# Attention stages: value projection, masks and stores moved; values products issued for two steps at once

**Trace summary.** One profiled execution on the slowest core, in us unless ns is written; L12 is line 12 of the kernel. 1 busy time (PEld: TensorE's weight loads), 2 busy tenths in 40 slices (PEclk: granted clock), 3 DMA queues, 4 the chain that ended last, 5 costly groups with the idle time before them and its releaser, 6 DMA issues. The chain is left out here.

```text
span 2584.2 us, 38424 instructions
## 1 busy us (share of the span) xinstructions
PE 2016.3 (78%) x11814; PEld 1353.6 (52%) x11814; DVE 1755.0 (68%) x4099; ACT 1082.6 (42%) x1794; POOL 746.2 (29%) x668
## 2 busy tenths in 40 slices
PE   6899956997799953329939849999994788873788
PEld 3233335884233332318826739999994322242677
DVE  5777658776777754752344568888887598854775
ACT  3355530003355541113315237777773355540344
POOL 2200020002200012324412015555552354435424
PEclk9899987998799976659979969999997899996999
DMA  4333126006433200023350035545553523205962
GB/s 141 116 76 74 44 76 256 37 0 205 138 69 76 50 17 6 9 92 110 108 165 1 1 147 188 225 181 227 186 214 115 162 70 79 69 20 190 305 199 64
DMA packets 167484, 291.17 MB, mean 113 GB/s; under 512 B 43568, under 2 KB 134192, under 8 KB 160688
## 3 DMA queue, kind: packets, MB, share of 16 engines
q1 hardware_dynamic: 145792, 159.91, 20.6%
q0 software_dynamic: 21552, 129.58, 14.0%
HBM read 208.13 MB, written 74.19 MB: 109 GB/s over the span
## 5 line engine op out<-in xcount | busy, mean ns | idle before, releaser
L1231 PE MATMUL l2f_e_banks<-l2f_e_xT,l2f_e_w1p 128*128 128x256 f32 x2208 | 270.5, 284 | 1.8 <-DVE l2f_e_w1p L1404 1.8
L1231 PEld LDWEIGHTS l2f_e_banks<-l2f_e_xT,l2f_e_w1p 128*128 128x128 f32 x2208 | 268.3, 193 | 2.2 <-issue 2.2
L648 DVE CUSTOM_DVE_ANT_0 l1x_a_junk<-l1x_a_s,l1x_mb 128x512 bf16<-128x512 f32 x256 | 164.8, 689 | 62.2 <-PE l1x_a_s L545 62.1
L983 PE MATMUL l0f_e_po<-l0f_w_parts,l0f_x_parts 128*128 128x512 f32 x768 | 176.1, 392 | 39.2 <-DVEq L1002 39.2
L648 DVE CUSTOM_DVE_ANT_0 l0x_a_junk<-l0x_a_s,l0x_mb 128x512 bf16<-128x512 f32 x256 | 164.8, 688 | 59.1 <-PE l0x_a_s L545 59.1
L983 PEld LDWEIGHTS l0f_e_po<-l0f_w_parts,l0f_x_parts 128*128 128x128 f32 x768 | 145.4, 189 | 69.8 <-DVEq L1001 39.4
L652 DVE TENSOR_REDUCE l3x_a_maxes<-l3x_a_s 128x1 f32<-128x512 f32 x256 | 158.2, 681 | 34.0 <-PE l3x_a_s L545 34.0
L620 ACT ACTIVATE l1x_a_prob<-l1x_a_st 128x1024 f32<-128x1024 f32 x128 | 130.8, 1026 | 113.5 <-PE l1x_a_st L560 113.5
L620 ACT ACTIVATE l0x_a_prob<-l0x_a_st 128x1024 f32<-128x1024 f32 x128 | 130.8, 1026 | 112.5 <-PE l0x_a_st L560 112.5
L620 ACT ACTIVATE l3x_a_prob<-l3x_a_st 128x1024 f32<-128x1024 f32 x128 | 126.3, 1024 | 103.9 <-PE l3x_a_st L557 103.9
L1410 DVE TENSOR_TENSOR l2f_e_ht<-l2f_e_hidden,l2f_e_ht 128x256 fp32r<-128x256 f32 x184 | 163.4, 897 | 1.3 <-ACT l2f_e_ht L1292 0.5
(11 more groups left out here) (570 smaller groups left out, 4522.3 us busy)
## 6 DMA issues: line engine op xcount, KB each, us to landing
leaf_x<-l0f_e_zero SPq DMA_DIRECT2D x12, 1024.0 KB
l3f_t_xg<-leaf_x SPq DMA_DIRECT2D x21, 512.0 KB
leaf_y<-l3f_t_y SPq DMA_DIRECT2D x21, 512.0 KB, 3.8
l3f_t_table<-tleaf SPq DMA_DIRECT2D x3, 3080.0 KB, 13.2
l1f_w<-e1rows SPq DMA_DIRECT2D x8, 1024.0 KB, 5.0
norm<-back SPq DMA_DIRECT2D x16, 512.0 KB, 7.2
qk_parts<-l0x_p_parts POOLq DMA_DIRECT2D x16, 384.0 KB
l0x_qs<-qk_parts SPq DMA_DIRECT2D x96, 64.0 KB, 2.8
```

The source lines that it names most:

```text
L648: dve.tensor_tensor_reduce(out=junk[:, T % 2, :], in0=ps_s[:, T % SBANKS, :], in1=mb[:, (g // GROUPS * TPB if per_row else 0) + qt, :], sc ...
L983: mm = pe.matmul(po[:, t % BANKS, :], x_parts[:, xp, c, t * P:(t + 1) * P], w_parts[u][:, wp, c, :], start=n == 0 and c == 0, stop=n == le ...
L1231: mm = pe.matmul(ph[n][:, s % HB, 0:BW], w1p[:, wp, c, n, j, :], xT[u][:, xp, c, b * BW:(b + 1) * BW], start=i == 0 and c == 0, stop=i == ...
```

**Old kernel.**

| what | before |
|---|---|
| median of 3 runs | 2591.84 us (2587.21 to 2592.58) |
| time of the profiled execution | 2585.85 us |
| its span in the profile | 2584.2 us |
| TensorE busy | 2016.3 us (78%) |
| VectorE busy | 1755.0 us (68%) |
| ScalarE busy | 1082.6 us (42%) |
| GpSimd busy | 746.2 us (29%) |
| granted TensorE clock, mean | 0.895 |

**Reference program.**

```python
q = _split_heads(queries @ Wq + bq)      # queries: layernorm of x
k = _split_heads(keys @ Wk + bk)         # keys, values: ctx_1024
v = _split_heads(values @ Wv + bv)
scores = jnp.einsum('bhqd,bhkd->bhqk', q, k) * SCALE
scores = jnp.where(mask[None, None, :, :], scores, neg)
probs = jax.nn.softmax(scores, axis=-1)
ctx = jnp.einsum('bhqk,bhkd->bhqd', probs, v)
return ctx.transpose(0, 2, 1, 3).reshape(B, Sq, D) @ Wo + bo
```

**Patch.**

- V: bias removed from it; batch row 0's four V tiles are made at the end of the projecting stage, the other twelve in the core between the first 24 score tiles, copied by ScalarE. The bias goes through the output weights into the output's bias, once.
- The context of all four batch rows is fetched in the layernorm stage, into the `prob` buffers that the core uses later; the output weights too.
- Masks: l1x's are converted by GpSimd in layer 0's experts stage and stored to DRAM as bfloat16; l1x loads two batch rows' masks in its projecting stage and the others in the core. l0x's mask is converted at the start of its projecting stage.
- Stores: the projecting stage waits for the stored parts of batch row 0 alone; the core waits for the others where it loads them.
- The values products of two steps are issued together, in every second step.
- In layer 0's feed-forward block the low parts of x and of the first weights go from GpSimd in the router stage to VectorE at the start of the experts stage.

```diff
...
+RING = 3
+V_EARLY = 1
...
+class MaskTiles:
+    def __init__(self, st, k, mask, out=None):
+        self.k, self.mask, self.out = k, mask, out or [st.sb(f"mask_out{n}", [P, TPB, S], BF16) for n in range(2)]
+        self.raw = [st.sb(f"mask_raw{n}", [P, TPB, S], mask[0].dtype) for n in range(2)]
+        self.raw_loaded, self.stored = ([st.sem(f"mask_{x}{n}") for n in range(2)] for x in ("raw_loaded", "stored"))
+        self.made = st.sem("mask_made")
+    def load(self, sp, b):
+        for n in range(2):
+            if b:
+                sp.wait_ge(self.made, 2 * b - 1 + n)
+            sp.dma_start(self.raw[n][:], self.mask[n][b * S:(b + 1) * S].rearrange("(t p) c -> p t c", p=P)).then_inc(self.raw_loaded[n], DMA)
+    def store(self, sp, b):
+        for n in range(2):
+            sp.wait_ge(self.made, 2 * b + 1 + n)
+            sp.dma_start(self.k.mask_tiles[n, b], self.out[n][:]).then_inc(self.stored[n], DMA)
+    def make(self, pool, b):
+        for n in range(2):
+            pool.wait_ge(self.raw_loaded[n], DMA * (b + 1))
+            if b:
+                pool.wait_ge(self.stored[n], DMA * b)
+            pool.tensor_scalar(self.out[n][:, 0:TPB], self.raw[n][:], 0, MASKED, ALU.is_equal, ALU.mult).then_inc(self.made, 1)
+def value_tile(pe, ps, ctx, wv, b, t):
+    for c in range(DC):
+        mm = pe.matmul(ps, ctx(b)[:, c, t * P:(t + 1) * P], wv[:, c, :], start=c == 0, stop=c == DC - 1)
+    return mm
+def place_values(act, vp, ps, b, t):
+    return act.copy(vp[:, GROUPS * b:GROUPS * (b + 1), t, :, 0:HD], ps.rearrange("p (g i d) -> p g i d", g=GROUPS, i=GH))
...
+                if tiles:
+                    tiles.load(sp, 0)
+                if mask and not tiles:
+                    for b in range(2):
+                        for n in range(2):
+                            sp.dma_start(mb[n][:, TPB * b:TPB * (b + 1), :], k.mask_tiles[n, b]).then_inc(mask_loaded, DMA)
+                    sp.wait_ge(mask_loaded, 4 * DMA)
+                sp.wait_ge(parts_stored[0], 4 * DMA)
...
-                with pe.Fori(0, B) as b:
-                    def project(o):
-                        which, m = ORDER[o]
+                for b in range(B):
+                    for o, (which, m) in enumerate(ORDER):
                         pe.wait_ge(rest_done, 4 * b + o + 1)
                         for c in range(DC):
-                            rhs = ctxb[:, c, :] if which else k.XNT[:, c, bass.ds(b * S, S)]
-                            mm = pe.matmul(pj[:, o, :], w[:, which, c, m * P:(m + 1) * P], rhs,
-                                           start=c == 0, stop=c == DC - 1)
+                            rhs = ctx(b)[:, c, :] if which else k.XNT[:, c, b * S:(b + 1) * S]
+                            mm = pe.matmul(pj[:, o, :], w[:, which, c, m * P:(m + 1) * P], rhs, start=c == 0, stop=c == DC - 1)
                         mm.then_inc(proj_full, 1)
-                    pe.wait_ge(ctx_ready, b + 1)
-                    project(0)
-                    project(1)
-                    pe.wait_ge(v_evac, TPB * b + ONE)
-                    for t in range(TPB):
-                        for c in range(DC):
-                            mm = pe.matmul(pv[:, t, 0:D], ctxb[:, c, t * P:(t + 1) * P], w[:, 2, c, :],
-                                           start=c == 0, stop=c == DC - 1)
-                        mm.then_inc(v_full, 1)
-                    project(2)
-                    project(3)
+                for n in range(TPB * V_EARLY):
+                    if n >= 4:
+                        pe.wait_ge(v_evac, n - 3)
+                    value_tile(pe, pv[:, n % 4, 0:D], ctx, wv, n // TPB, n % TPB).then_inc(v_full, 1)
...
+                for n in range(TPB * V_EARLY):
+                    act.wait_ge(v_full, n + 1)
+                    place_values(act, vp, pv[:, n % 4, 0:D], n // TPB, n % TPB).then_inc(v_evac, 1)
...
+                if tiles:
+                    tiles.make(dve, 0)
...
-                        for t in range(TPB):
-                            dve.wait_ge(v_full, TPB * b + t + 1 + ONE)
-                            dve.tensor_tensor(vp[:, bass.ds(GROUPS * b, GROUPS), t, :, 0:HD],
-                                              pv[:, t, 0:D].rearrange("p (g i d) -> p g i d", g=GROUPS, i=GH),
-                                              bvb[:].rearrange("p (g i d) -> p g i d", g=GROUPS, i=GH), ALU.add).then_inc(v_evac, 1)
...
-                        if mask and per_row:
-                            convert(b)
-                if mask and not per_row:
-                    convert(0)
...
+                pool.wait_ge(ones_done, 2)
+                pool.tensor_copy(bvw[:], over(bvc[:], P)).then_inc(ones_done, 1)
+                for b in range(B):
+                    for o, (which, m) in enumerate(ORDER):
+                        pool.wait_ge(lo_done, 4 * b + o + 1 + ONE)
+                        dst = qk_dram[which, :, GROUPS * b + 2 * m:GROUPS * b + 2 * m + 2].rearrange("r g i d t -> (g i d) r t")
+                        pool.dma_start(dst, parts[b % 2][:, o, :, :]).then_inc(parts_stored[b], DMA)
+                    if b in (1, 2):
+                        pool.wait_ge(parts_stored[b - 1], 4 * DMA)
                         pool.sem_inc(parts_free, 1)
...
+                    if g % GROUPS == 0:
+                        sp.wait_ge(parts_stored[g // GROUPS], 4 * DMA)
...
+                    if per_row and g % GROUPS == 1 and GROUPS < g < 3 * GROUPS:
+                        load_mask(g // GROUPS + 1)
...
+                    if n == 0 and pair == 0:
+                        pe.wait_ge(v_evac, LATE)
+                        pe.wait_ge(bias_step, 1)
...
+                def late_values(n):
+                    if n >= GH - 1:
+                        pe.wait_ge(v_evac, n - (GH - 1) + 1)
+                    value_tile(pe, ps_st[:, n % (GH - 1), 0:D], ctx, wv, V_EARLY + n // TPB, n % TPB).then_inc(v_full, 1)
                 for T in range(GH * AHEAD):
                     scores(T)
+                    if T % 2 and T // 2 < LATE:
+                        late_values(T // 2)
+                    if T == GH * TPB:
+                        for c in range(DC):
+                            mm = pe.matmul(ps_st[:, GH - 1, 0:D], bvw[:, c, :], w_out[:, c, :], start=c == 0, stop=c == DC - 1)
+                        mm.then_inc(bias_full, 1)
...
-                    if n:
+                    if n % 2 == 0 and n:
+                        values(n - 2)
                         values(n - 1)
+                values(STEPS - 2)
...
+                for n in range(LATE):
+                    act.wait_ge(v_full, n + 1)
+                    place_values(act, vp, ps_st[:, n % (GH - 1), 0:D], V_EARLY + n // TPB, n % TPB).then_inc(v_evac, 1)
...
-                    if m == TPB - 1:
+                    if m == AHEAD - 1:
                         dve.wait_ge(const_loaded, NCONST * DMA)
+                        dve.wait_ge(bias_full, 1)
+                        dve.tensor_tensor(bob[:], bob[:], ps_st[:, GH - 1, 0:D], ALU.add).then_inc(bias_step, 1)
+                        dve.wait_ge(bias_step, 1)
...
+        prob = [sb(ctx, f"prob{r}", [P, GH, S]) for r in range(RING)]
+        wv, bvc, bvw = sb(ctx, "wv", [P, DC, D]), sb(ctx, "bvc", [P, DC]), sb(ctx, "bvw", [P, DC, P])
...
+            return prob[b // 2][:, DC * (b % 2):DC * (b % 2 + 1), :]
...
+            prefetch = [(ctx_of(0), a["ctxT"].rearrange("(c p) n -> p c n", p=P)[:, :, 0:S])]
+            prefetch += [(w[:, j], x.rearrange("(c p) n -> p c n", p=P)) for j, x in enumerate((wq, wk))]
+            prefetch += [(wv[:], wv_dram.rearrange("(c p) n -> p c n", p=P)), (qkb[:, 0, :], bq), (qkb[:, 1, :], bk), (bvc[:], bv),
+                         (w_out[:], wo.rearrange("(c p) n -> p c n", p=P))]
+            prefetch += [(ctx_of(b), a["ctxT"].rearrange("(c p) n -> p c n", p=P)[:, :, b * S:(b + 1) * S]) for b in range(1, B)]
...
-                if start:
-                    start.lows(pool)
...
+    def low(self, dve, n, done):
+        parts, x = list(self.pieces())[n]
+        dve.tensor_tensor(parts[:, 1], x, parts[:, 0].bitcast(F32), ALU.subtract).then_inc(done, 1)
...
+                for b in range(B):
+                    tiles.make(pool, b)
...
+                for b in range(B):
+                    tiles.load(sp, b)
+                    tiles.store(sp, b)
...
-                dve.sem_inc(w_low, 2 + 1)
+                dve.sem_inc(w_low, 1)
...
+                start.low(dve, 0, x_low)
+                start.low(dve, B, w_low)
+                for n in range(1, B):
+                    start.low(dve, n, x_low)
+                start.low(dve, B + 1, w_low)
...
```

More of the change, by code:

```diff
@@ L239, in attention_project @@
         rest = st.sb("rest", [P, 4, S])
[L240 to L244, removed]
+        tiles = MaskTiles(st, k, mask, mb) if mask and not mask[2] else None
+        mask_loaded = st.sem("mask_loaded")
         pj = st.ps("pj", [P, 4, S])
```

(81 more changed lines are left out.)

49 lines of the change are left out of this document (16 added, 33 removed).

**Estimate beforehand.** The prediction took TensorE to bound the kernel where the change acts most. Its terms, 68 us saved in projecting, 26 given back and 14 gained by pairing, summed to -56 us: 2536 us, range 2508 to 2568.

**After the run.** Run time went down by 1.2%.

| what | before | changed |
|---|---|---|
| median | 2589.53 us (2584.54 to 2592.58, 4 runs) | 2557.91 us (2554.99 to 2558.33, 4 runs) |
| ratio | | 0.9877, 95% interval 0.9858 to 0.9897 |
| profiled span | 2584.2 us | 2556.5 us |
| granted TensorE clock, mean | 0.895 | 0.896 |

The changed kernel is 31.6 us (1.2%) faster. The predicted time was 2536 us, in a range of 2508 to 2568 us.

A forecast was written before the change was run, and what follows sets the result against it.

The forecast's parts named there:

- Projecting stage: Projecting in three layers and l1x: about 44 us saved by moving V, 9 in l1x, 15 of idle time; 68 us.
- The twelve V tiles in the fill: Start of each core: some 10.8 us of V matmuls added; with a rising clock charged 6 us a layer, 18.
- Layernorm: Layernorm stages: fetching more costs 2 us each, 6 us in all.
- Values products: Cores: issuing two steps together halves changeovers of 0.2 us; gain 6 us per masked layer, about 2 in l3x, 14.
- the strongest way to slower: Three cores: VectorE's maxima fall behind in steps without values, TensorE waits 62 us; about 2605 us, slower chance 0.06.
- The estimate of 6 us in each: Masked layers' cores: pairing halves the changeovers of values products, 32 x 0.2 us, saving 6 us in each.
- Experts stage: Experts stage: starts two VectorE low parts later, at 1.226 us each, a loss of 2.5 us.

**Why the time was inside the range, with two terms on the wrong side.**

The kernel went from 2589.53 to 2557.91 us; the prediction was 2536 us, within 2508 to 2568. The main cause of the saving is the projecting stage: without most of V and without the wait for all stored parts, its stretch up to the core's first matmul fell from 179.2 to 113.2 us over the three layers. The main cause that the gain stopped at 31.6 us is the pairing, that is the issuing of two steps' values products together in every second step: the changed kernel without it took 2528.36 us, 29.5 us less, and the kernel before with the pairing alone 2615.06 us, 26.7 us more than its runs of before (2588.35 us).

That the time lies inside the range is luck: the values products missed by 38 us, more than the 32 us from the prediction to the end of its range, and the router and experts stages missed by 10 us the other way and the fill by 5.

- **Projecting stage, 68 us predicted: 66.0 measured.** The sum is right by two misses that offset each other. Up to the end of the last projection the three layers shortened by 18.4, 24.0 and 14.2 us, 56.6 in all where 53 were predicted for V and the masks; waits of 0.6 to 0.8 us for each next batch row's context, which the prediction had not counted in l0x and l3x, went too. From there to the core's first matmul they shortened by 1.7, 6.5 and 1.2 us, 9.4 where 15 were predicted: TensorE's idle time in l0x did fall from 10.31 to 5.16 us, but batch row 0's V takes most of the difference, and SyncE issues the loads of row 0's parts from 43.2 to 57.5 us, past the last projection at 55.0.
- **The twelve V tiles in the fill (the core's first 24 score tiles), 18 us predicted: 13.3 measured.** The granted clock was higher with more work there, as predicted, in l0x 0.86 instead of 0.50, and 10.8 us of matmuls lengthened that fill by 4.4 us.
- **Layernorm, 6 us predicted: 3.8 measured in l1x and l3x together.** In l0x the projecting stage started no later (27.2 against 27.5 us).
- **Values products, 14 us of gain predicted: 24.1 us lost over the three cores.** This step failed. A core takes 64 steps; in each, TensorE makes four score tiles for VectorE's row maxima, into one of three banks each, and the transposed scores, and before the change also the values products of one step. In the masked layers (l0x, l1x) a step without values products still has twelve matmuls at a spacing of 0.22 us, 2.6 us, and VectorE's four maxima need 2.6 us from start to start, so VectorE nearly keeps up. In l3x it has eight, 1.7 us, and VectorE needs 2.4 us. In every second such step VectorE also splits the maxima of a group of four steps (two small operations and a transpose that make them operands of the transposed scores), 2.2 us in l3x against 0.6 in the masked layers. TensorE then waited 2.4 us for a bank, where it had waited 1.4, and ran at half clock for some microseconds after many of these waits: the clock of l3x's core was 0.91 with the pairing and 0.99 without, in otherwise equal kernels. That is 16.5 us of longer busy time and 11 us of idle time, in a core of 248.9 against 221.1 us. The prediction named this very path as the strongest way to slower, but in all three layers, and put no cost of it into the sum.
- **Why the masked layers won nearly nothing.** The estimate of 6 us in each was too large at its root: two steps' values products take 1.85 us to the next matmul instead of 2 x 1.00, and with the pairing alone TensorE's busy time in l0x fell by 4.1 us. And the core shrank by 1.0 us in l0x and 2.5 in l1x; the waits for the placing of the maxima by DMA (the transfer of the split maxima into those operands) took back 2.1 us in l0x (2.6 against 0.5).
- **Experts stage, a loss of 2.5 us predicted: a gain of 7.9 from the router's first matmul to the experts' first.** This step failed in sign. The low parts were charged to VectorE, and they do cost 2.5 us there; but the router stage before had run them on GpSimd beside VectorE's chain of small operations, and the prediction counted nothing for taking them away from there. In the kernel before, a 128 x 256 product of two operands took 2.45 us there instead of 0.42:

```profile
378.58 2.45 DVE L874 TENSOR_TENSOR l0f_r_one<-l0f_r_one,l0f_r_ranks 128x256 f32<-128x256 f32 x1
```

  With the low parts put back on GpSimd the changed kernel took 39.1 us again instead of 30.6 from the router's first VectorE operation to the experts' first matmul. The Trainium skill's GPSIMD Engine Reference, section 8 (Key points), says that GpSimd shares its SBUF interfaces with VectorE and contends with VectorE's instructions that have two SBUF inputs or run in a two-port mode; the trace agrees, with 2.46 us for a product of two inputs and 0.42 us for the reduction right behind it, which has one.
- **l3x's splitting is drawn out in the same way**, and its cost could be read from the trace before (ns, shortest, median and longest of 16), first in l3x and then in l0x, where GpSimd is nearly idle in the core (14 of 235 us):

```profile
L657 DVE TENSOR_SCALAR l3x_a_nm<-l3x_a_maxes x16: 175/1066/1072, 2069.2 to 2279.4; 128x16 bf16<-128x16 f32 x16
L659 DVE SCALAR_TENSOR_TENSOR l3x_a_nm<-l3x_a_maxes,l3x_a_nm x16: 175/964/965, 2069.4 to 2280.5; 128x16 bf16<-128x16 f32 x16
L657 DVE TENSOR_SCALAR l0x_a_nm<-l0x_a_maxes x16: 174/175/175, 94.5 to 315.8; 128x16 bf16<-128x16 f32 x16
```

  In one run of the changed kernel without GpSimd's causal weighting in l3x's core they took 0.18 us, and the core 230.4 instead of 248.9 us.

Settled: that the pairing costs l3x's core 25 to 28 us, shown by undoing it and by doing it alone (in a further run with the pairing that core took 253.1 us, so a few us of this are scatter). Settled too: that most of the loss hangs on the splitting and the steps without values products together. Making the maxima seven steps ahead instead of six moves the splitting into a step with values products, and in part away from GpSimd's work; it took 18.2 us off that core with the pairing and nothing without it, so that with seven steps the pairing costs 7.9 us there (230.7 against 222.8) instead of 27.8. Seven steps don't cure the core, as the waits for maxima give way to waits for their placing by DMA, with the pairing (3.0 to 22.4 us) and without it (7.3 to 16.8). Open: how the loss divides between GpSimd's slowing of the splitting and the short step itself, since each run that took one away touched the other or has no unpaired twin. The clock's share is read from two traces and was not tested by itself.

**What to carry to other kernels.**

Work that one engine does in each step also spaces what it hands to the next one. Before bunching it, compare the emptied step with the time that the other engine needs in that step, its extra operations included: here a step of 1.7 us against maxima of 2.4 plus a splitting of 2.2 us in one layer cost 25 to 28 us, while 2.6 against 2.6 plus 0.6 neither won nor lost more than 2.5 us in two others built by the same code. And when an operation moves between VectorE and GpSimd, look for what shortens or stretches beside it on the other engine, not only at its own duration.

**What the runs showed of the hardware that was not expected.**

- A wait of 2.38 us of TensorE in l3x's core was followed by matmuls at half rate. The stretches around it in the changed kernel (start and end, length, busy time of TensorE, weight loads, VectorE, ScalarE and GpSimd, granted clock, DMA share, GB/s):

```profile
2092.00:2103.00 11.00, 10.56 (x79) 3.67 (x67) 8.51 (x16) 6.90 (x8) 3.06 (x3) 1.00 0.33 86
2103.00:2105.60 2.60, 0.29 (x2) 0.00 (x0) 2.53 (x5) 1.24 (x2) 2.60 (x3) 1.00 0.22 46
2105.60:2110.40 4.80, 4.74 (x38) 1.86 (x39) 2.05 (x6) 0.52 (x1) 1.61 (x2) 0.64 0.07 12
2110.40:2119.50 9.10, 8.66 (x52) 2.85 (x50) 7.76 (x13) 6.70 (x9) 3.27 (x3) 1.00 0.45 104
```

  The granted clock is 1.00 before and during the wait, 0.64 in the busy stretch after it, a mix of the two levels 1.2 and 2.4 GHz, and 1.00 again. Not each wait does it: one of 2.37 us that ended at 2121.94 us of the same core was followed by matmuls at full rate. Ten of that core's fourteen waits of 1.8 to 2.4 us for maxima came with a stretch of 4 to 8 us at a granted clock under 0.95 (in slices of 1 us); without the pairing, where these waits were 1.4 us, there was one such stretch in the whole core. The Trainium skill's TensorE: Matmul & The Clock Gate, section HAM oscillation, describes a kernel whose engine fell to half rate in each wait between its stretches of work; the trace agrees in part, as the clock fell with ten of the fourteen waits and not with each.
- A VectorE operation of 0.17 us on 128 x 16 values took 1.07 us beside GpSimd's operations of 1.0 to 1.3 us, so here the cost did not shrink with the operation.
